# Half-head feature steps for the first tile, and all layer-norm statistics ahead of the first shift

### What is the reference?

```python
def _feature_map(t, K):
    f = jnp.einsum('hdf,bhld->bhlf', K, t)
    feats = jnp.concatenate([jax.nn.softmax(f, axis=-1), jax.nn.softmax(-f, axis=-1)], axis=-1)
    return jnp.maximum(feats, EPS)
x_n = _layernorm(x)
q, k, v = _heads(x_n @ Wq), _heads(x_n @ Wk), _heads(x_n @ Wv)     # 16 heads of 64
qf, kf = _feature_map(q, Kq), _feature_map(k, Kk)
kv = jnp.cumsum(kf[:, :, :, None, :] * v[..., None], axis=2)
o = jnp.einsum('bhlf,bhldf->bhld', qf, kv)
z = jnp.einsum('bhlf,bhlf->bhl', qf, jnp.cumsum(kf, axis=2)) + EPS
x = x + (o / z[..., None]) @ Wo
```

### Which lines change?

The rows of batches 1 to 3 are loaded ahead of the query weights. GpSimd clears the diagonal feature kernels in two parts, keys first, so that the load of the key kernels waits for the first part alone. The statistics of batches 1 to 3 and their variances stand before the first shift on VectorE. For tile 0, sums, scalings and clamps are done for eight heads at a time, and the transposes of a group wait for their half alone. ScalarE's second key exponential stands ahead of one copy of folded query weights. Counts of semaphores are adapted.

```diff
--- before.py
+++ after.py
@@ -197,6 +197,7 @@
 
         ROUNDS = 8
         DVE_BATCH = 72
+        HALVES = (slice(0, H // 2), slice(H // 2, H))
 
         with nc.Block() as block:
 
@@ -219,12 +220,12 @@
                 rows_of(0)
                 sp.wait_ge(s_k, 3)
                 kernels(0, Kk)
-                rows_of(1)
+                for b in range(1, B):
+                    rows_of(b)
                 weights(1, Wq)
+                sp.wait_ge(s_k, 4)
                 kernels(1, Kq)
                 sp.dma_start(wv[:, :, :], Wv.rearrange("(k p) n -> p k n", p=P)).then_inc(s_wv, 16)
-                rows_of(2)
-                rows_of(3)
                 sp.dma_start(wo[:, :, :], Wo.rearrange("(k p) n -> p k n", p=P)).then_inc(s_wo, 16)
                 sp.dma_start(m_row.rearrange("p b m -> p (b m)"),
                              on.rearrange("b m -> (b m)").unsqueeze(0).broadcast_to([P, B * M])).then_inc(s_on, 16)
@@ -267,14 +268,15 @@
             @block.gpsimd
             def _(pool):
                 make_identity(pool, ident[:, :], s_k)
-                pool.memset(k_diag[:, :, :, :], 0.0).then_inc(s_k, 1)
+                for m in range(2):
+                    pool.memset(k_diag[:, m], 0.0).then_inc(s_k, 1)
                 pool.memset(half[:, :], -0.5).then_inc(s_k, 1)
                 pool.memset(causal[:, :], 1.0).then_inc(s_k, 1)
-                pool.wait_ge(s_k, 5)
+                pool.wait_ge(s_k, 6)
                 pool.affine_select(out=causal[:, :], in_=causal[:, :], compare_op=ALU.is_ge, fill=0.0,
                                    base=0, pattern=[[1, P]], channel_multiplier=-1).then_inc(s_k, 1)
                 pool.memset(v1[:, :, :, HD:VW], 0.0).then_inc(s_k, 1)
-                pool.wait_ge(s_k, 7)
+                pool.wait_ge(s_k, 8)
                 pool.memset(v1[:, :, :, HD:HD + 1], 1.0).then_inc(s_k, 1)
 
                 def power(n, a, z):
@@ -284,25 +286,27 @@
 
                 power(0, 0, TB)
 
-                def scale(m, t, par):
-                    wait(pool, summed[m], t + 1)
-                    e = feat[m][:, par].rearrange("p h (s f) -> p (h s) f", s=2)
-                    nc.gpsimd.tensor_tensor(e, e, fsum[:, m].unsqueeze(2).broadcast_to([P, 2 * H, HD]),
+                def scale(m, t, par, hs=slice(0, H), part=1):
+                    wait(pool, summed[m], t + part + 1)
+                    e = feat[m][:, par, hs].rearrange("p h (s f) -> p (h s) f", s=2)
+                    d = fsum[:, m, 2 * hs.start:2 * hs.stop]
+                    nc.gpsimd.tensor_tensor(e, e, d.unsqueeze(2).broadcast_to([P, d.shape[1], HD]),
                                             ALU.mult).then_inc(scaled[m], 1)
 
-                scale(0, 0, 0)
-                scale(1, 0, 0)
                 power(1, TB, T)
+                for m in range(2):
+                    for half_of, hs in enumerate(HALVES):
+                        scale(m, 0, 0, hs, half_of)
                 scale(0, 1, 1)
 
                 pool.memset(last_row[:, :], 0.0).then_inc(s_k, 1)
-                pool.wait_ge(s_k, 9)
+                pool.wait_ge(s_k, 10)
                 pool.affine_select(out=last_row[:, :], in_=last_row[:, :], compare_op=ALU.not_equal, fill=1.0,
                                    base=-(KR - 1), pattern=[[0, 1]], channel_multiplier=1).then_inc(s_k, 1)
                 pool.memset(q_aug[:, :], 0.0).then_inc(s_k, 1)
                 pool.memset(zero[:, :], 0.0).then_inc(s_k, 1)
                 pool.memset(max_parts[:, :, :, :], 0.0).then_inc(s_k, 1)
-                pool.wait_ge(s_k, 12)
+                pool.wait_ge(s_k, 13)
                 pool.wait_ge(s_c, 48)
                 for s in range(2):
                     nc.gpsimd.tensor_copy(ck[:, s, :].rearrange("p (d h) -> p d h", h=XH),
@@ -415,8 +419,10 @@
                 def transposes(t, g, par):
 
                     for m in (1, 0):
-                        if g == 0:
-                            wait(pe, f_ready[m], t + 1)
+                        if t == 0 and g % 2 == 0:
+                            wait(pe, f_ready[m], g // 2 + 1)
+                        elif g == 0:
+                            wait(pe, f_ready[m], t + 2)
                             wait(pe, oT_ready, 2 * t)
                         wait(pe, fT_ready[m], 4 * t + g)
                         for h in range(G):
@@ -669,7 +675,7 @@
                 def v_copy(t, half, par):
                     wait(act, v_proj, 2 * t + half + 1)
                     wait(act, o_done, 4 * (t - 1))
-                    wait(act, s_k, 8)
+                    wait(act, s_k, 9)
                     v = pP[:, 512 * half:512 * half + 512] if t else FIRST_V[half]
                     nc.scalar.copy(v1[:, par, 8 * half:8 * half + 8, 0:HD], v.rearrange("p (h d) -> p h d", h=H // 2)
                                    ).then_inc(v_copied, 1)
@@ -721,8 +727,8 @@
                 exponentials(0, 0, 0, 0)
                 w_copy(4)
                 w_t_copy(6)
+                exponentials(0, 0, 1, 0)
                 w_copy(5)
-                exponentials(0, 0, 1, 0)
                 w_t_copy(7)
                 w_copy(6)
                 w_copy(7)
@@ -814,7 +820,9 @@
                                             ALU.subtract, ALU.mult).then_inc(xn_ready, 1)
 
                 normalise(0)
-                statistics(1)
+                for b in range(1, B):
+                    statistics(b)
+                variances(TB, T)
 
                 def shift(m, t, half, par, own):
 
@@ -832,17 +840,19 @@
                                             lo[:, m, hs].unsqueeze(2).broadcast_to([P, H // 2, HD]), f,
                                             ALU.subtract).then_inc(shifted[m], 1)
 
-                def denominators(m, t, par, own):
-                    wait(dve, expd[m], 2 * t + 2)
-                    wait(dve, scaled[m], t)
+                def denominators(m, t, par, own, hs=slice(0, H), part=1):
+                    wait(dve, expd[m], 2 * t + part + 1)
+                    if t:
+                        wait(dve, scaled[m], t + 1)
+                    d = fsum[:, m, 2 * hs.start:2 * hs.stop]
                     own.did(nc.vector.tensor_reduce(
-                        fsum[:, m], feat[m][:, par].rearrange("p h (s f) -> p (h s) f", s=2), AX_X, ALU.add))
+                        d, feat[m][:, par, hs].rearrange("p h (s f) -> p (h s) f", s=2), AX_X, ALU.add))
                     own.wait()
-                    nc.vector.reciprocal(fsum[:, m], fsum[:, m]).then_inc(summed[m], 1)
-
-                def clamp(m, t, par):
-                    wait(dve, scaled[m], t + 1)
-                    nc.vector.tensor_scalar(feat[m][:, par], feat[m][:, par], FEAT_EPS, None,
+                    nc.vector.reciprocal(d, d).then_inc(summed[m], 1)
+
+                def clamp(m, t, par, hs=slice(0, H), part=1):
+                    wait(dve, scaled[m], t + part + 1)
+                    nc.vector.tensor_scalar(feat[m][:, par, hs], feat[m][:, par, hs], FEAT_EPS, None,
                                             ALU.max).then_inc(f_ready[m], 1)
 
                 def mask(t, g):
@@ -891,7 +901,7 @@
                         dve.wait_ge(s_on, 16)
                         rows.did(nc.vector.tensor_reduce(any_on[:, g:g + 1], m_row[:, g:g + 1, :], AX_X, ALU.max))
                     elif (c, g) == (2, 0):
-                        dve.wait_ge(s_k, 11)
+                        dve.wait_ge(s_k, 12)
                         rows.wait()
                         rows.did(nc.vector.tensor_scalar(q_scale[:, :], any_on[:, :], XD ** -0.5, None, ALU.mult))
                         rows.did(nc.vector.tensor_scalar(big[:, :], any_on[:, :], MASKED, None, ALU.mult))
@@ -935,7 +945,7 @@
                 def split_max():
 
                     dve.wait_ge(max_done, NEW)
-                    dve.wait_ge(s_k, 13)
+                    dve.wait_ge(s_k, 14)
                     rows.did(nc.vector.tensor_copy(max_parts[:, :, :, 0], neg_max[:, :, :]))
                     rows.wait()
                     rows.did(nc.vector.tensor_tensor(max_rest[:, :, :], neg_max[:, :, :], max_parts[:, :, :, 0], ALU.subtract))
@@ -954,19 +964,20 @@
 
                 shift(0, 0, 0, 0, own)
                 shift(0, 0, 1, 0, own)
+                denominators(0, 0, 0, own, HALVES[0], 0)
                 normalise(1)
-                statistics(2)
-                denominators(0, 0, 0, own)
+                denominators(0, 0, 0, own, HALVES[1], 1)
                 shift(1, 0, 0, 0, own)
                 shift(1, 0, 1, 0, own)
-                denominators(1, 0, 0, own)
-                clamp(0, 0, 0)
+                denominators(1, 0, 0, own, HALVES[0], 0)
+                denominators(1, 0, 0, own, HALVES[1], 1)
+                clamp(0, 0, 0, HALVES[0], 0)
+                clamp(0, 0, 0, HALVES[1], 1)
+                clamp(1, 0, 0, HALVES[0], 0)
                 shift(0, 1, 0, 1, own)
-                clamp(1, 0, 0)
```

(5 more changed lines are left out.)

### Where does the old version spend its time?

The page is one execution under the profiler, slowest core; times in us unless marked ns, Lnnn a source line. Parts: engine busy times, 40 slices in busy tenths (PEclk is TensorE's granted clock), DMA queues, the critical chain, the costliest instruction groups (busy, mean ns, idle before and its releaser), DMA issues. The chain is left out here.

```text
span 1312.1 us, 19492 instructions
## 1 busy us (share of the span) xinstructions
PE 1207.0 (92%) x6678; PEld 736.1 (56%) x6679; DVE 973.1 (74%) x1757; ACT 619.9 (47%) x1167; POOL 323.8 (25%) x277
## 2 busy tenths in 40 slices
PE   7899999999999999879999999999999845999975
PEld 5577777887787778743333343334332223666654
DVE  5888868877877687677778777877889455777646
ACT  4333333333333333227677767766777712444432
POOL 2422264224322222112100210120000312666640
PEclk9899999999999999989999999999999976999998
DMA  7000033000400000014800660173040160112224
GB/s 249 20 1 1 6 73 73 1 0 1 75 1 1 1 1 1 1 54 77 167 3 7 114 128 0 31 121 72 14 183 1 48 186 24 60 61 64 64 85 152
DMA packets 61888, 72.99 MB, mean 56 GB/s; under 512 B 14336, under 2 KB 53376, under 8 KB 61168
## 3 DMA queue, kind: packets, MB, share of 16 engines
q1 hardware_dynamic: 55712, 59.46, 19.6%
q0 software_dynamic: 3792, 10.36, 2.6%
q10 hardware_dynamic: 2304, 2.10, 0.5%
HBM read 52.86 MB, written 18.78 MB: 55 GB/s over the span
## 5 line engine op out<-in xcount | busy, mean ns | idle before, releaser
L1584 ACT ACTIVATE pt<-pR 128x512 f32<-128x512 f32 x512 | 287.9, 600 | 101.0 <-PE pR L1471 94.5
L1679 DVE TENSOR_REDUCE neg_max<-pS 128x1 f32<-128x1024 f32 x240 | 288.0, 1219 | 62.5 <-PE pS L1449 60.9
L1471 PE MATMUL pR<-qs,ks 100*128 100x512 bf16 x512 | 187.9, 386 | 3.8 <-DVE qs L1654 2.4
L1449 PE MATMUL pS<-ks,qs 100*128 100x512 bf16 x480 | 144.9, 384 | 7.3 <-DVE neg_max L1679 5.7
L1483 PE MATMUL b_pO<-pt,b_v 128*32 128x512 f32 x1024 | 137.9, 611 | 2.3 <-ACT pt L1584 1.8
L1471 PEld LDWEIGHTS pR<-qs,ks 100*128 100x128 bf16 x512 | 49.2, 98 | 149.4 <-ACT pt L1584 46.0
L397 PE MATMUL pP<-w_feat,a_xT 128*128 128x512 f32 x244 | 116.4, 601 | 0.7 <-ACT w_feat L654 0.7
L290 POOL TENSOR_TENSOR kf<-kf,fsum 128x2048 f32<-128x2048 f32 x16 | 57.9, 3620 | 202.2 <-DVE fsum L841 202.2
L290 POOL TENSOR_TENSOR qs<-qs,fsum 128x2048 f32<-128x2048 f32 x16 | 58.8, 3673 | 147.8 <-DVE fsum L841 147.8
L455 PE MATMUL pO<-v,am 128*128 128x96 f32 x512 | 91.2, 275 | 0.0
L681 ACT COPY qfT<-pT 128x512 f32<-128x512 f32 x64 | 37.1, 579 | 109.5 <-PE pT L423 109.5
(11 more groups left out here) (340 smaller groups left out, 2188.7 us busy)
## 6 DMA issues: line engine op xcount, KB each, us to landing
ks<-k_scr SPq DMA_DIRECT2D x8, 768.0 KB
qs<-q_scr SPq DMA_DIRECT2D x24, 256.0 KB
k_scr<-f SPq DMA_DIRECT2D x18, 256.0 KB, 2.7
ks<-k_scr SPq DMA_DIRECT2D x8, 512.0 KB
ks<-in_L_ffn_w_dram SPq DMA_DIRECT2D x2, 2048.0 KB, 9.9
ks<-in_L_ffn_w_dram SPq DMA_DIRECT2D x4, 1024.0 KB, 9.4
c_y<-y_rows SPq DMA_DIRECT2D x16, 256.0 KB, 3.0
cx<-in_ctx_dram SPq DMA_DIRECT2D x3, 768.0 KB, 12.6
```

The lines of the kernel that those rows point to most:

```text
L1449: ins = pe.matmul(pS1[:, slot, 512 * half:512 * half + 512], qs[0:KR, bass.ds(par, 1), h, P * t:P * t + P].rearrange("r a n -> r (a n)"), ...
L1471: pe.matmul(ring[bank], ks[0:KR, bass.ds(par, 1), h, P * j:P * j + P].rearrange("r a n -> r (a n)"), qs[0:KR, bass.ds(par, 1), h, :].rearr ...
L1584: nc.scalar.activation(pt[:, j % 2, i, :], ring[bank], ACT.Exp).then_inc(exp_done, 1)
L1679: nc.vector.tensor_reduce(neg_max[:, hg % 2, u // G, u % G:u % G + 1], pS1[:, u % 2, :], AX_X, ALU.max, negate=True).then_inc(max_done, 1)
```

### How fast was the old version?

| | |
|---|---|
| median of three runs | 1312.89 us |
| profiled execution, its time | 1313.97 us |
| profiled execution, its span | 1312.1 us |
| mean granted TensorE clock | 0.971 |
| TensorE busy | 1207.0 us, 92% |
| VectorE busy | 973.1 us, 74% |
| ScalarE busy | 619.9 us, 47% |
| GpSimd busy | 323.8 us, 25% |

### Faster or slower?

About level: a run takes 0.21% less time than it did.

The changed kernel takes 1310.63 us (median of 20 runs, 1308.84 to 1317.78), the kernel before 1313.86 us (median of 20, 1310.26 to 1317.40). The ratio is 0.9979 with a 95% interval of 0.9969 to 0.9989: 2.8 us faster (1313.86 x 0.0021), between 1.4 and 4.1. The forecast was 5.2 us.

The account below looks back on a forecast made before the run. It took TensorE's opening wait for tile 0's features, a chain through VectorE and GpSimd, as the bound. First transposes 4.4 us and second mask about 5 us earlier; 5.2 us off 1312.9 gives 1307.7 us, range 1304.8 to 1311.0.

Parts of the forecast that it names:

- First feature transposes 4.4 us earlier, near 39.0 us: Opening of the first attention: with query halves passing alone, TensorE's first feature transpose starts near 39.0 instead of 43.39 us.
- both query sums: On VectorE in the opening: it is through the sums of both query halves near 37.2 us.
- the 0.5 us charged for the query weights: In the opening: 0.5 us of delay because the exponential placed ahead holds up the fold of the query weights.
- the key clamps 1.2 us: On VectorE after both query sums: clamping the keys takes about 1.2 us, before the clamp of the first query half.
- The idea that the first query half can pass alone: In tile 0: its sum runs under the second exponential, its scaling takes about half of 4.47 us, its clamp half the time.
- The second mask about 5 us earlier: Behind the first scores: the second mask, no longer held by products at half clock, comes about 5 us earlier.
- The key sum of tile 1, forecast 3.5 us earlier: On VectorE: tile 1's key sum, at 49.4 us before the change, should come 3.5 us earlier.
- Statistics out of VectorE's queue as part of the gain: Statistics and variances holding VectorE from 43.25 to 45.7 us move into its 4.80 us of idle time before 17.28 us.
- The query weights arrive 3 us later without harm: Loading 1 MB of rows first delays the query weights some 3 us, to about 16 us; first use is at 20.7 us.
- A lead is carried through unchanged: Behind the opening TensorE works 26.03 of 27 us per tile, so the lead is neither absorbed nor enlarged.
- The way to slower, in which the fall of the clock moves to the dense stretch: Behind the pause: 9 us at about half clock cost 4.5 us more, query projections 2 to 3 us late; 1317 us; slower 0.03.

### Why was the forecast right in direction and nearly twice too large?

The forecast was 5.2 us faster, and measured were 2.8. The main cause: a second wait ahead of TensorE's first scores took back 1.9 of the 2.5 us that working by half the heads had won. The first transposes of tile 0's features moved forward by 2.5 us (from 26.11 to 23.61 us after VectorE's first shift), the first scores by 0.6 us (28.75 to 28.17). In the kernel before, ScalarE had finished its exponential for tile 1 (at 42.21 us) when the transposes came (43.39). In the changed kernel that exponential waits for a shift that VectorE now does after the clamps, and the two copies that the scores need stand behind it in ScalarE's program. With the copies put ahead of it, the scores came at 25.73 and the first output addition 2.3 us earlier. The wait did its harm together with TensorE's clock, which stood at its lower level behind it: with the wait left in place and only the clock kept up by extra products, the output addition came 2.35 us earlier too. The two amounts are nearly one and the same; with the copies ahead, one product in each pause (a clock of 0.94 from 40 to 50 us), and the key clamps moved as well, the total was 2.8 us. These gains are read from one profiled execution each; the timed ratios (0.9977 with the copies ahead, 0.9961 with two and three products, 0.9953 with all, 0.9979 for the change itself) have overlapping intervals and neither confirm nor refute them.

Point by point:

- *First feature transposes 4.4 us earlier, near 39.0 us.* This step failed first. They came 3.2 us earlier, of which 0.7 us is an earlier first shift. Up to both query sums the sum held: they were through 0.4 us sooner after the first shift than forecast (19.5 against 19.9 us), and the 0.5 us charged for the query weights measured about 0.25 (the second query exponential started 16.73 instead of 16.49 us after the first shift). Then it charged the key clamps 1.2 us; they took 3.55, as they ran while GpSimd scaled the queries. Moved to where GpSimd was idle they took 1.29 us, and the transposes came 1.4 us earlier. The idea that the first query half can pass alone failed with it: its clamp waits for the scaling of the second half (2.38 us instead of 0.69 us), so the chain is shortened by the overlap of sums and scaling, but not by half of the scaling.
- *The second mask about 5 us earlier, since the products before it would no longer run at half clock.* This step failed most, and the forecast of 5.2 us hangs on it. The mask came 1.44 us earlier, of which 0.72 us is an earlier first shift. The key sum of tile 1, forecast 3.5 us earlier, came 1.9 us earlier (47.53 against 49.43 us). I had followed VectorE and TensorE, not ScalarE's order, and taken for granted that a shorter pause keeps the clock. The pause became two, 2.46 and 2.78 us, and the granted clock from 40 to 50 us was 0.52. With two and three extra products in the pauses the clock stayed at 1.00 and the stretch from first scores to second mask took 4.73 instead of 7.56 us: 2.8 us is the price of half clock.
- *Statistics out of VectorE's queue as part of the gain.* Their new place was read rightly: they end at 16.22 us, before the first shift at 16.56. But their old place cost nothing: with the loads and statistics moved and nothing else, the first mask came at the same 30.95 us after the first shift, now with VectorE waiting 2.38 us for TensorE's scores, the second mask at 36.08 (36.07 and 36.45 in two traces of the kernel before), and the ratio was 0.9995 (0.9979 to 1.0012).
- *The query weights arrive 3 us later without harm.* Right: they landed at about 15.7 instead of 13.1 us, and their first transposes follow the first shift by 3.41 us in both kernels.
- *A lead is carried through unchanged.* Right for this pair (1.90 us at the first output addition, 1.87 at the last) and for every execution in which the clock stays up: from the first to the last output addition, five of nine profiled executions, of both kernels and of three variants, took 491.97 to 492.05 us. Three took 1.7 us more, one of the kernel before among them, with a granted clock of 0.94 to 0.96 from 545 to 572 us, and the one with the copies ahead took 2.9 us more, with 0.92 from 500 to 545 us. Such a fall costs as much as the effects looked for here. The reason given, that TensorE works 26.03 of 27 us per tile, was misread: a tile takes 32.8 us on average; TensorE was busy for 187.5 of the 190 us from 110 to 300 us.
- *The way to slower, in which the fall of the clock moves to the dense stretch.* It did not come: behind the first scores the clock was low for no longer than before (0.61 over 7.56 us up to the second mask, 0.60 over 7.70 us before), so it cost gain, not time.

What the traces account for is less than what was timed. Measured from the first shift, the changed kernel is 0.7 us ahead of one trace of the kernel before and 1.2 us ahead of the other at the first output addition; timed are 2.8 us, at least 1.4. Where the rest arises stays open. Between the last output addition and the end nine profiled executions took from 734.8 to 740.5 us; the three without half-head steps (two of the kernel before, one with loads and statistics moved alone) took 737.7, 739.2 and 740.5, the six with them 734.8 to 737.2. From 1080 to 1140 us the granted clock was 0.79 or 0.80 in those three and 0.81 to 0.86 in the six. Whether that is more than chance was not tested, and the code there is the same.

### What carries over to other kernels?

When one engine is made to deliver earlier, read the program order of every engine that takes it further: here the next one sat behind an unrelated operation whose input the change had made later. Splitting a chain over GpSimd and VectorE in halves gained little here, since VectorE's clamp on the first half (0.69 us alone) was held until GpSimd was nearly through the second (2.38 us). And compare traces from an event that both share and before the next fall of the clock: the opening shifted by 0.9 us between executions (16.53 to 17.44 us), and a fall of the clock some 450 us later took back 2.9 us.

### What was not expected of the hardware?

- A blocked clamp shows as a long one and not as idle time: 2.38 us for an instruction of 0.69 us. The changed kernel's list of waits from 34 to 53 us has no wait for GpSimd at all.
- The blocking went the other way too. In the kernel before, the whole key clamp started 0.16 us ahead of GpSimd's scaling of the queries; the clamp took 1.16 us (the query clamp, with GpSimd idle, took 1.23) and the scaling 4.47 us, where the same scaling of the keys, with no clamp beside it, took 3.62.
- The granted clock fell on pauses much shorter than the 5.2 us of the kernel before. With the copies first, TensorE paused for 2.47 and then 0.68 us, and the clock of 40 to 50 us was 0.66.
- In the opening the clock rises at different times in the same program. The fourth group of weight transposes took 1.06 us at 13.40 in one trace of the kernel before and 0.60 us at 13.28 in the other, and the first shift followed at 17.28 and 16.53 us.
